# Silu by tanh of half the argument in a two-layer attention and expert kernel

## What was changed

silu(a) = a / (1 + exp(-a)) is computed as 0.5 a (1 + tanh(a/2)). ScalarE applies Tanh with scale 0.5 instead of Exp with scale -1. On VectorE the addition of 1, the reciprocal and the product with a become one combined operation (tanh + 1) * a, and the factor 0.5 goes into the gate, which becomes a combined operation (0.5 * value) * other instead of a product. `ts` is tensor with scalar, `tt` tensor with tensor, `stt` scalar and two tensors. The tiles are 128x128 float32.

```diff
--- before.py
+++ after.py
@@ -1091,7 +1091,7 @@
                 act.wait_ge(s_hb, b + A1)
                 if not isinstance(b, int) or b > 0:
                     act.wait_ge(s_a, b + (A1 - 1))
-                A(sde[:, 0:HM], h[:, 0:HM], ACT.Exp, scale=-1.0).then_inc(s_e, 1)
+                A(sde[:, 0:HM], h[:, 0:HM], ACT.Tanh, scale=0.5).then_inc(s_e, 1)
 
             def sh_zhi(b):
                 act.wait_ge(s_zT, b + A1)
@@ -1149,7 +1149,7 @@
             def hidden_exp(t):
                 act.wait_ge(d_h, D1 + t)
                 copy(qk[:, 256 * (t % 2):256 * (t % 2) + 256], ps[:, t % 2, 0:2 * HM])
-                A(de[:, HM * (t % 2):HM * (t % 2) + HM], ps[:, t % 2, 0:HM], ACT.Exp, scale=-1.0).then_inc(d_e, 1)
+                A(de[:, HM * (t % 2):HM * (t % 2) + HM], ps[:, t % 2, 0:HM], ACT.Tanh, scale=0.5).then_inc(d_e, 1)
 
             def z_hi(t):
                 act.wait_ge(d_zT, D1 + t)
@@ -1548,17 +1548,13 @@
 
             def sh_silu(b):
                 dve.wait_ge(s_e, b + A1)
-                ts(sde[:, HM:2 * HM], sde[:, 0:HM], 1.0, None, ALU.add).then_inc(s_e1, 1)
-                dve.wait_ge(s_e1, b + A1)
-                nc.vector.reciprocal(sde[:, 0:HM], sde[:, HM:2 * HM]).then_inc(s_r, 1)
-                dve.wait_ge(s_r, b + A1)
-                tt(h[:, 2 * HM:3 * HM], h[:, 0:HM], sde[:, 0:HM], ALU.mult).then_inc(s_a, 1)
+                stt(h[:, 2 * HM:3 * HM], sde[:, 0:HM], 1.0, h[:, 0:HM], ALU.add, ALU.mult).then_inc(s_a, 1)
 
             def sh_gate(b):
                 dve.wait_ge(s_a, b + A1)
                 if not isinstance(b, int) or b > 0:
                     dve.wait_ge(s_gn, b + (A1 - 1))
-                tt(h[:, 3 * HM:4 * HM], h[:, 2 * HM:3 * HM], h[:, HM:2 * HM], ALU.mult).then_inc(s_g, 1)
+                stt(h[:, 3 * HM:4 * HM], h[:, 2 * HM:3 * HM], 0.5, h[:, HM:2 * HM], ALU.mult, ALU.mult).then_inc(s_g, 1)
 
             def sh_gstats(b):
                 dve.wait_ge(s_g, b + A1)
@@ -1731,10 +1727,8 @@
             def gated(t):
                 h12 = qk[:, 256 * (t % 2):256 * (t % 2) + 256]
                 dve.wait_ge(d_e, D1 + t)
-                link(ts(h[:, 0:HM], de[:, HM * (t % 2):HM * (t % 2) + HM], 1.0, None, ALU.add))
-                link(nc.vector.reciprocal(h[:, HM:2 * HM], h[:, 0:HM]))
-                link(tt(h[:, 0:HM], h12[:, 0:HM], h[:, HM:2 * HM], ALU.mult))
-                link(tt(h[:, 2 * HM:3 * HM], h[:, 0:HM], h12[:, HM:2 * HM], ALU.mult))
+                link(stt(h[:, 0:HM], de[:, HM * (t % 2):HM * (t % 2) + HM], 1.0, h12[:, 0:HM], ALU.add, ALU.mult))
+                link(stt(h[:, 2 * HM:3 * HM], h[:, 0:HM], 0.5, h12[:, HM:2 * HM], ALU.mult, ALU.mult))
                 link(nc.vector.bn_stats(st[:, 2, :], h[:, 2 * HM:3 * HM]))
                 nc.vector.bn_aggr(mv[:, 2, :], st[:, 2, :]).then_inc(d_var, 1)
 
```

## The computation

```python
x1 = jnp.einsum('btd,hd->bth', x, sw1) + sb1
x2 = jnp.einsum('btd,hd->bth', x, sw2) + sb2
sh = _ln(jax.nn.silu(x1) * x2, s_ln_g, s_ln_b)            # shared layer, h = 128
shared_out = jnp.einsum('bth,dh->btd', sh, sw3) + sb3
x_moe = x[index_b, index_t]                               # 512 tokens
...
h1 = jnp.einsum('md,ehd->meh', x_moe, ew1) + eb1          # 8 experts, the best one counts
h2 = jnp.einsum('md,ehd->meh', x_moe, ew2) + eb2
z = _ln(jax.nn.silu(h1) * h2, sel_ln_g, sel_ln_b)
out_all = jnp.einsum('meh,edh->med', z, ew3) + eb3
```

## The kernel as it stood

| | |
|---|---|
| median of 3 runs | 835.39 us (835.33 to 836.73) |
| the profiled execution, its span | 835.16 us, 833.4 us |
| PE busy | 723.0 us (87%) |
| DVE busy | 650.1 us (78%) |
| ACT busy | 337.4 us (40%) |
| POOL busy | 379.1 us (45%) |
| ACT table loads | 1, of 1.28 us |
| chain that ended last | PE 69%, DVE 17%, POOL 5%, issue 5%, ACT 4% |

### Its profile

How to read it: one execution, slowest core, us unless ns; L and a number is a source line. 1 busy time by engine, 2 the same in 40 slices (tenths; PEclk the granted TensorE clock), 3 DMA queues, 4 the chain that set the end, 5 groups by cost and what they waited for, 6 DMA issues and landing times.

```text
span 833.4 us, 29134 instructions
## 1 busy us (share of the span) xinstructions
PE 723.0 (87%) x10978; PEld 571.7 (69%) x10978; DVE 650.1 (78%) x1858; ACT 337.4 (40%) x710; POOL 379.1 (45%) x647
## 2 busy tenths in 40 slices
PE   4788469999999999999999999998889888734895
PEld 3567447888888888888888888876556656412673
DVE  4786556787878788887877888789999999845965
ACT  4656224444343444434343444434445545412200
POOL 2788712435353454535444453543345345254132
PEclk9766589999999999999999999999999999955797
DMA  7776300000000000000000000002221222122000
GB/s 272 244 238 226 140 2 2 4 2 4 2 3 3 2 4 3 3 3 3 3 4 3 3 4 9 9 22 73 91 89 60 78 90 80 32 86 75 5 1 6
DMA packets 24655, 41.24 MB, mean 49 GB/s; under 512 B 3727, under 2 KB 16665, under 8 KB 24267
## 3 DMA queue, kind: packets, MB, share of 16 engines
q1 hardware_dynamic: 23096, 37.39, 13.6%
q0 software_dynamic: 704, 1.71, 0.8%
q10 hardware_dynamic: 726, 0.30, 0.1%
HBM read 30.86 MB, written 8.91 MB: 48 GB/s over the span
## 4 chain that ended last, share of the span: by engine, by line
PE 69%; DVE 17%; POOL 5%; issue 5%; ACT 4%; DMA 1%; POOLq 0%; ACTq 0%; DVEq 0%; SPq 0%
PE ps L480 7%; PE ps L474 7%; PE ps L482 6%; PE ps L481 6%; PE ps L684 6%; PE ps L666 5%; DVE mx L1403 5%; PE ps L616 4%; PE ps L722 3%; PE ps L724 3%; PE ps L723 3%; PE ps L618 3%; PE ps L617 3%; PE ps L608 2%; POOL w_lo L1826 2%
## 5 line engine op out<-in xcount | busy, mean ns | idle before, releaser
L1040 ACT ACTIVATE pT<-ps 128x1024 f32<-128x1024 f32 x96 | 93.1, 1022 | 124.5 <-PE ps L666 124.5
L1799 POOL TENSOR_TENSOR rs<-mv,cst 128x1 f32<-128x1 f32 x132 | 31.2, 236 | 178.6 <-DVE mv L1174 140.9
L1403 DVE TENSOR_REDUCE mx<-ps 128x16 f32<-128x2048 f32 x48 | 109.4, 2280 | 1.0 <-PE ps L639 1.0
L1887 POOL TENSOR_TENSOR y<-y,vec 128x256 f32<-128x256 f32 x32 | 23.2, 726 | 170.7 <-DVE y L1177 170.7
L722 PE MATMUL ps<-xh,w_hi 128*128 128x128 bf16 x512 | 99.4, 219 | 0.0
L723 PE MATMUL ps<-xl,w_hi 128*128 128x128 bf16 x512 | 99.3, 219 | 0.0
L724 PE MATMUL ps<-xh,w_lo 128*128 128x128 bf16 x512 | 99.3, 219 | 0.0
L1801 POOL TENSOR_TENSOR rs<-rs,cst 128x1 f32<-128x1 f32 x132 | 73.2, 554 | 10.3
L480 PE MATMUL ps<-w_hi,hh 128*128 x256 | 69.8, 273 | 0.0
L481 PE MATMUL ps<-w_hi,hl 128*128 x256 | 69.8, 273 | 0.0
L482 PE MATMUL ps<-w_lo,hh 128*128 x256 | 69.8, 273 | 0.0
(11 more groups left out here) (366 smaller groups left out, 2495.1 us busy)
## 6 DMA issues: line engine op xcount, KB each, us to landing
stage<-in_w SPq DMA_DIRECT2D x32, 384.0 KB, 3.7
vec<-in_vec SPq DMA_DIRECT2D x4, 896.0 KB, 5.8
vec<-in_tw SPq DMA_DIRECT2D x12, 256.0 KB, 2.8
ctxc<-in_ctx SPq DMA_DIRECT2D x19, 128.0 KB, 2.2
comb<-x SPq DMA_DIRECT2D x16, 128.0 KB, 1.7
comb<-t SPq DMA_DIRECT2D x16, 128.0 KB, 1.8
shared<-x1b SPq DMA_DIRECT2D x16, 128.0 KB, 1.7
out<-x SPq DMA_DIRECT2D x16, 128.0 KB, 1.8
```

Of the source, the lines that this page charges most:

```text
L1040: A(pT[:, 8 * a:8 * a + 8, :].rearrange("p h q -> p (h q)"), ps[:, 2 * a:2 * a + 2, :].rearrange("p g k -> p (g k)"), ACT.Exp, scale=SCALE ...
L1403: nc.vector.tensor_reduce(mx[:, :], att.rearrange("p g s k -> p (g s) k"), AX.X, ALU.max, negate=True).then_inc(m_max, 1)
```

## Forecast, written ahead of the run

Causal blocks were bound by waits from row maxima through TensorE and ScalarE to VectorE's o_norm, sh_low, gate and next maxima. 835.4 + 5.7 - 4.3 = 836.8 us, stated as 836.3 for partial collisions, range 831.0 to 838.5.

## Measured

The edit cost 1.0% of the run time.

The changed kernel takes 844.0 us (median of 4, 842.92 to 846.06) against 835.36 us before (median of 4): ratio 1.0101, 95% interval 1.0083 to 1.0119. It is 8.6 us slower, outside the predicted range. One of the 13 runs of the kernel before that stand beside the last experiment was a slow one of 932.82 us, and it is left out there. The profiled execution has a span of 842.1 us; busy are PE 728.7 us, DVE 635.5, ACT 337.4, POOL 379.3. VectorE does 14.6 us less work, ScalarE the same, and there is still one table load.

The account below looks back on a forecast made before the run.

Parts of the forecast that it names:

- The silu is off the chain in a full block: Causal stage: replacing 0.19 + 0.95 + 0.29 us of silu by about 0.35 us gives VectorE idle time, no shorter period.
- GpSimd moves and the gate is held up: Causal blocks with weights: subtraction starts ahead of the gate in nine more blocks, 9 x 0.63 = +5.7 us.
- The price of a longer wait: Causal stage: a collided block priced from the one at 694 to 707 us, period 12.77 us instead of 12.14.
- The end of the kernel: Last blocks 0.4 to 0.5 us twice and 1.1 us, first and last experts' tile 1.1 us each: together -4.3 us.
- The combined gate: Shared layer's gate as a combined operation: 0.05 us more per gate.
- The combined silu: VectorE's one operation for the silu: about 0.35 us, estimated from 0.48 to 0.50 us for twice the width.
- A second table load: ScalarE: tanh needing another table than exp would add loads (the one took 1.28 us), mostly hitting idle ScalarE; little weight.

Follow-up runs that it names:

- the last experiment: The kernel before with the tanh and the two combined operations in the chosen experts' tiles only: 834.12 us beside 836.5 us, ratio 0.9975.

## Afterwards

### Why the prediction was wrong

**The main cause.** The shorter silu made GpSimd's subtraction of expert weights start ahead of VectorE's gate instead of behind it. The gate waited for it, TensorE's wait for the row maxima grew from 1.5 to 2.1 or 2.2 us, and in five of the eleven blocks concerned the granted clock then fell to 0.50 for about 3 us. Together the causal stage became 13.7 us longer. With a wait that puts the subtraction behind the gate again, and all else of the change kept, the kernel took 828.95 us, 15 us less than the changed kernel's 844.0 us.

**The silu is off the chain in a full block: right.** The prediction said that a full VectorE (11.47 us in 12.14) would gain idle time there and no period. With the collision removed by that wait the periods are 12.10 us with VectorE busy for 10.42 us: 1 us less work, 0.04 us less time.

**GpSimd moves and the gate is held up: right in cause and nearly in size.** It expected nine more blocks to collide, each for 0.63 us, 5.7 us in all. All nine did, and none in part only (gates of 0.99 to 1.05 us). In a plain block the subtraction started 11.59 us behind the last row maxima instead of 12.03 us, and the gate where it had. The plain periods went to 12.81 us, 0.67 us each, 6.1 us with the small shifts beside them (13.7 less the clock's 7.6). The order decides, not the form: with the gate of the changed kernel as a plain product again the time was 844.92 us. The Trainium skill, page "SBUF — State Buffer", section "Who interferes with whom", says that a VectorE instruction with two SBUF inputs contends with a GpSimd instruction that reads SBUF, that the shared ports are "an exclusive lock", and that issue order decides who blocks. The trace agrees where GpSimd is first: the subtraction from 651.38 to 652.54 us, the gate starting at 651.69 and ending at 652.69 us, 1.00 us for an operation of 0.28 us. With GpSimd's order changed in the old kernel the subtraction had a longer lead, and the gate again ended 0.14 to 0.15 us behind it, after 0.80 us (0.51 us of lead) or 0.57 us (0.73 us of lead): what a collision costs is the part of the subtraction that is still left when the gate starts. The one that was first was not untouched either. In the nine blocks of before with the gate ahead it took 0.36 to 0.42 us instead of 0.28, and the subtraction 1.21 to 1.22 us instead of 1.16.

**The price of a longer wait: the step that failed.** The prediction took one collided block, 12.77 us, as the whole price of a collision. It left TensorE's clock out of the sum. Five blocks after the change have periods of 14.20, 14.29 and three times 14.38 us instead of 12.81 us: 71.63 - 5 x 12.81 = 7.6 us. When TensorE's wait was filled with 32 useless products (wait 0.4 us, collision kept), all blocks stayed near 12.8 us at clock 1.00 and the time fell to 836.94 us, 7.1 us less. That is almost the very number predicted, 836.3 or 836.8 us, and the causal stage of that run was 6.0 us longer than before, for the 5.7 forecast. The trace of before held a hint of the missing term. After its first collided block the wait was 2.1 us and the clock stayed at 1.00; after the second in a row the wait was 2.6 us, and the clock was 0.50 from 722.5 us on (waits, then windows):

```profile
PE ps L645 <- DVE mtile L1411: 2.1, 1, 2.1
...
PE ps L645 <- DVE mtile L1411: 2.6, 1, 2.6
```

```profile
722.50:723.50 1.00, 1.00 (x7) 0.69 (x6) 0.69 (x6) 0.48 (x2) 0.00 (x0) 0.50 0.00 0
```

It was no proof. That is the last such wait of the stage, and with the subtraction put behind the gate, and so without a collision, the clock fell at this place too, behind a wait of 1.9 us.

The Trainium skill, page "TensorE: Matmul & The Clock Gate", section "What's actually happening", states that "the default state is throttled, and activity releases the throttle". The run with the filled wait fits this: clock 1.00 in all those blocks.

**The end of the kernel: right, and right in size.** The prediction expected 4.3 us off the chain after the last full block; the trace has 6.0 us less there. The silu gave 4.4 of them: 0.25 and 0.4 us in the last blocks where 0.4 to 0.5 was expected twice, 1.25 us where 1.1 was, and in the first and last experts' tile 1.25 us each (0.56 and 0.65 us with gaps instead of 1.81 and 1.90) where 1.1 was. The other 1.6 us are the clock: a stretch of 5.85 us at 0.53 before runs in 4.27 us at 1.00 after. That is not the change's work. With the change in the experts alone the code of this stretch is that of before, and there too it ran at 1.00. That kernel took 834.12 us beside 836.5 us, 2.4 us less for the experts' part.

**Smaller terms.** The combined gate was put 0.05 us above the product; free of collisions both take 0.28 us. The combined silu was put at 0.35 us; it took 0.26. A second table load was given little weight: the trace has one load of 1.28 us before and after, and ScalarE's tanh takes 0.31 us as its exp did. The Trainium skill, page "ScalarE: Activation LUTs", section "Table sets: the hidden batching unit", puts exp and tanh into one set, and the trace agrees.

**The account.** 836.8 us forecast by the sum, + 7.6 for the clock in the causal stage, + 0.4 for larger collisions, - 1.7 at the end (1.6 of it the clock), + 1.1 in stages whose code is unchanged: 844.2 us, measured 844.0. The 1.1 us are not explained. The other kernels' causal stages began at 561.2 to 562.2 us too, against 560.51 us in the trace of before, in two of them with the code of before up to there, so they are most likely spread between executions.

**What stays open.** These runs do not settle when the clock falls. In full blocks it fell behind five of ten waits of 2.1 or 2.2 us in the changed kernel, behind two of seven of 1.9 us in the old kernel with the subtraction moved up, and behind none of 1.5 us; at the end of the stage it fell behind 1.9 us even without a collision. The old kernel with the subtraction moved up (842.03 us) shows only that the new silu isn't needed for it. In the experts' stage the low clock falls on other products from trace to trace, and the same code took 59.49 to 61.78 us there.

### What to carry to other kernels

Removing work from an engine off the chain moves the engines that wait for it. Ask which GpSimd operation now starts just ahead of a VectorE operation with two SBUF inputs on the chain, and tie the order with a semaphore: here one wait turned a loss of 8.6 us into a gain of about 7 (828.95 us beside 836.3 for the kernel before). Price a longer TensorE wait with the granted clock behind it, from a stretch where several such waits follow each other, and not from a single block.

### What the runs showed of the hardware that was not expected

A repeated wait of 2.2 us, once in 12.8 us, with TensorE otherwise busy, was enough to drop the granted clock to 0.50 in five of eleven blocks, 1.5 us lost each time. Idle time of TensorE behind the same collision cost 7.1 us more than useless products in its place. The row maxima, whose input is in PSUM, took 2.28 us with and without the same subtraction beside them, while the gate with its two SBUF inputs went from 0.28 to 1.00 us. And a combined operation of 128x128 float32 takes the same 0.28 us as a plain product, although at 128x256 and from other operands it had shown 0.48 to 0.50 us.
